# Chunk 0's order of loads and stores, and the turning of tokens on TensorE

### Which function is being tuned?

```python
xn = layernorm(x)                                # x: [16, 4096, 1024] float32
xx = shift(xn, 1 token)                          # zero ahead of the first
k = (xn*mk + xx*(1-mk)) @ Wk.T                   # the same for v and r, with their own mixes
s = (sigmoid(r) * wkv(decay, first, k, v)) @ Wo.T    # wkv: a stabilised scan over the tokens
h = gelu(lin(xn, fake_quant8(W_fc), b_fc, A_fc, B_fc))   # 1024 -> 4096, with a rank-16 branch
g = silu(lin(h, fake_quant8(W_proj), b_proj, A_proj, B_proj))
y = x + s * g
# fake_quant8: scale = max|W| / 127 over the whole matrix, then rounding to multiples of it
```

### What does the change do?

Seven things. (1) SyncE fetches all four token blocks ahead of the weights, blocks 2 and 3 into the buffer `first`; the casts of Wr wait for them. (2) The cast slabs of Wr, Wk and Wv are no longer stored in chunk 0; chunk 1 casts them again from the float32 inputs and stores them then. (3) The loads of W_proj in chunk 0 (`stage_proj`, `pass_pair`) are issued by ScalarE. (4) Every chunk's tokens are turned on TensorE and copied out by ScalarE; the transposing transfers go. (5) A row of `xn_ct` is padded by 2 elements in place of 16. (6) From chunk 1 on `middle2` and the first projection exchange banks. (7) In chunk 0 the projection of group 3 stands ahead of the first three outputs.

```diff
-XW = TC + 16
+XW = TC + 2
...
 def is_cast(n):
-    return n < 8 or (n < NSLAB and (n - 8) % 6 < 2)
+    if n < NSLAB:
+        return n < 8 or (n - 8) % 6 < 2
+    return n < NSLAB + 8 or (n < 2 * NSLAB and (n - NSLAB - 8) % 6 >= 4)
...
+        MOVED = {41: 1, 42: -1}
         def bank_a(n):
+            if n >= A_LEN:
+                n += MOVED.get(n % A_LEN, 0)
             return PA[:, (n % 4) * 512:(n % 4 + 1) * 512]
...
 # TensorE
                 def open_a(n):
-                    if n >= 4:
+                    if n >= A_LEN and n % A_LEN in (41, 42, 45):
+                        e.wait_ge(a_A, n - 3 + {41: 1, 42: -1, 45: 1}[n % A_LEN])
+                    elif n >= 4:
                         e.wait_ge(a_A, n - 3)
...
-                def turn(tb):
-                    e.wait_ge(v_xn, tb + 1)
+                def turn(c, tb):
+                    e.wait_ge(v_xn, 4 * c + tb + 1)
                     if tb >= 2:
-                        e.wait_ge(a_T, tb - 1)
+                        e.wait_ge(a_T, 4 * c + tb - 1)
+                    elif c > 0:
+                        e.wait_ge(v_e1, 8 * (c - 1) + 7 + tb)
...
                 middle2(0)
+                for tb in range(4):
+                    turn(1, tb)
                 magnitude(1)
                 project_first()
                 for g in range(3):
                     project_end(0, g)
+                project(0, 3)
                 for g in range(3):
                     output(0, g)
-                for g in range(3, 8):
+                project_end(0, 3)
+                output(0, 3)
+                for g in range(4, 8):
...
                     project(i, 0)
+                    if i + 1 < NCH:
+                        turn(i + 1, 0)
+                        turn(i + 1, 1)
                     middle2(i)
                     project(i, 1)
+                    if i + 1 < NCH:
+                        turn(i + 1, 2)
+                        turn(i + 1, 3)
...
 # VectorE, rounding of a slab in chunk 0
-                    e.wait_ge(q_st[n % RING], 16 * (n // RING))
+                    if kept(n) > 0:
+                        e.wait_ge(q_st[n % RING], kept(n))
...
                 largest_fc(1)
-                largest_fc(2)
                 for cb in range(CB):
                     mix(0, cb)
-                for s in (3, 4, 5, 6, 7, 0):
+                for s in (2, 3, 4, 5, 6, 7, 0):
                     largest_fc(s)
...
 # ScalarE
                 e.wait_ge(v_sc, 1)
+                pass_pair(0)
...
                         terms(0, db)
+                        stage_proj(db)
+                        if db < 6:
+                            pass_pair(db)
...
+                for tb in range(4):
+                    turned(1, tb)
                 inverse(0, 7)
...
                     inverse(i, 7)
+                    if ahead:
+                        turned(i + 1, 0)
+                        turned(i + 1, 1)
                     middle2(i)
+                    if ahead:
+                        turned(i + 1, 2)
+                        turned(i + 1, 3)
...
 # GpSimd
+                for s in range(2):
+                    e.wait_ge(q_x[s], 16 * 2)
                 for db in range(8):
                     cast_slab(slab_r(0, db), w_wr, db)
...
+                e.wait_ge(v_qd, 12)
+                for db in range(8):
+                    cast_slab(slab_r(1, db), w_wr, db)
+                for db in range(8):
+                    cast_slab(slab_k(1, db), w_wk, db)
+                    cast_slab(slab_v(1, db), w_wv, db)
...
 # SyncE
-                fetch_x(0, 0)
-                fetch_x(0, 1)
-                stage_fc(1)
-                stage_fc(2)
-                fetch_x(0, 2)
-                fetch_x(0, 3)
-                for s in range(3, 8):
+                for s in range(1, 8):
                     stage_fc(s)
                 e.wait_ge(v_xn, 4)
                 e.wait_ge(pe_T, 4)
                 stage_fc(0)
-                for db in range(8):
-                    keep_cast(slab_r(0, db), wr_s, db)
-                pass_pair(0)
                 for fb in range(4):
                     keep_fc(fb)
-                for s in range(8):
-                    keep_cast(slab_k(0, s), wk_s, s)
-                    keep_cast(slab_v(0, s), wv_s, s)
-                    if s < 7:
-                        for fb in range(4 * s + 4, 4 * s + 8):
-                            keep_fc(fb)
-                        stage_proj(s + 1)
-                    if s < 5:
-                        pass_pair(s + 1)
+                for s in range(7):
+                    for fb in range(4 * s + 4, 4 * s + 8):
+                        keep_fc(fb)
...
-                turn(1)
```

More of the change, by code:

```diff
@@ L71, in is_cast, with is_rounded, is_kept, kept @@
 def is_cast(n):
-    return n < 8 or (n < NSLAB and (n - 8) % 6 < 2)
+    if n < NSLAB:
+        return n < 8 or (n - 8) % 6 < 2
+    return n < NSLAB + 8 or (n < 2 * NSLAB and (n - NSLAB - 8) % 6 >= 4)
+def is_rounded(n):
+    return n < NSLAB and not is_cast(n)
+def is_kept(n):
+    return is_rounded(n) or (n >= NSLAB and is_cast(n))
 def landed(n):
-    if n < NSLAB:
-        return 16 * sum(1 for m in range(n % RING, n + 1, RING) if is_cast(m))
-    return 16 * (n // RING - NSLAB // RING + 1)
+    return 16 * sum(1 for m in range(n % RING, n + 1, RING)
+                    if is_cast(m) == is_cast(n) and not is_rounded(m))
+def kept(n):
+    return 16 * sum(1 for m in range(n % RING, n, RING) if is_kept(m))
 FC_REST = [fb for fb in range(FB) if fb % 4]
@@ L211, in build_nc @@
         q_hml = sem("q_hml"); q_wo = sem("q_wo")
-        q_T = [sem(f"q_T{cb}") for cb in range(CB)]
         q_stg = [sem(f"q_stg{s}") for s in range(8)]
@@ L260, in slab @@
                 def slab(n):
-                    if n < NSLAB and not is_cast(n):
+                    if is_rounded(n):
                         e.wait_ge(v_fq, 4 * ((n - 8) // 6) + (n - 8) % 6 - 1)
@@ L287, in middle @@
                     for cb in range(CB):
-                        if i > 0:
-                            e.wait_ge(q_T[cb], 64 * i)
-                        o = cb * XW + 16
+                        if i > 0 and cb == 0:
+                            e.wait_ge(a_T, 4 * (i + 1))
+                        o = cb * XW + 2
                         t = e.matmul(p, afc[:, cb * 128:(cb + 1) * 128],
@@ L411, in _ @@
                 for tb in range(4):
-                    turn(tb)
+                    turn(0, tb)
                 receive(0)
@@ L453, in _, with tokens @@
             def _(e):
+                def tokens(c, tb):
+                    if c == 0 and tb >= 2:
+                        return first[:, (tb - 2) * 1024:(tb - 1) * 1024]
+                    return xld[:, tb % 2 * 1024:(tb % 2 + 1) * 1024]
                 def stats(c, tb):
@@ L461, in stats @@
                         e.bn_stats(st[:, tb * 12 + half * 6:tb * 12 + half * 6 + 6],
-                                   xld[:, s * 1024 + half * 512:s * 1024 + half * 512 + 512]
+                                   tokens(c, tb)[:, half * 512:half * 512 + 512]
                                    ).then_inc(v_st, 1)
@@ L473, in normalise @@
                     m = 4 * c + tb
-                    s = tb % 2
                     e.wait_ge(a_rs, 2 * c + tb // 2 + 1)
@@ L479, in normalise @@
                         e.wait_ge(v_fq, 6)
-                    elif c > 1 and tb == 0:
-                        for cb in range(CB):
-                            e.wait_ge(q_T[cb], 64 * (c - 1))
+                    elif c > 1:
+                        e.wait_ge(pe_T, m - 3)
                     e.tensor_scalar(xnn[:, tb * 1024:(tb + 1) * 1024],
-                                    xld[:, s * 1024:(s + 1) * 1024],
+                                    tokens(c, tb),
                                     mv[:, 2 * tb:2 * tb + 1], rs[:, tb:tb + 1],
@@ L490, in previous @@
                     if c % 8 == 0:
-                        e.memset(xn3[:, :, 15:16], 0.0).then_inc(v_pv, 1)
+                        e.memset(xn3[:, :, 1:2], 0.0).then_inc(v_pv, 1)
                     else:
                         e.wait_ge(v_mv, 8 * c)
-                        e.tensor_copy(xn3[:, :, 15:16], xn3[:, :, 527:528]
+                        e.tensor_copy(xn3[:, :, 1:2], xn3[:, :, 513:514]
                                       ).then_inc(v_pv, 1)
@@ L499, in mix @@
                     o = cb * XW
-                    now, ago = xn_ct[:, o + 16:o + 528], xn_ct[:, o + 15:o + 527]
+                    now, ago = xn_ct[:, o + 2:o + 514], xn_ct[:, o + 1:o + 513]
                     d = num if cb % 2 == 0 else den
[L502 to L505, removed]
                     if cb == 0:
+                        e.wait_ge(a_T, 4 * (c + 1))
                         e.wait_ge(v_pv, c + 1)
@@ L794, in deviation, with turned @@
                                  scale=-0.5).then_inc(a_rs, 1)
-                def turned(tb):
-                    e.wait_ge(pe_T, tb + 1)
```

(73 more changed lines are left out.)

### What does the profiler show before the change?

How to read it: one execution, slowest core, us unless ns; L and a number is a source line. 1 busy time by engine, 2 the same in 40 slices (tenths; PEclk the granted TensorE clock), 3 DMA queues, 4 the chain that set the end, 5 groups by cost and what they waited for, 6 DMA issues and landing times.

```text
span 3010.5 us, 42802 instructions; the slowest of 8 cores (2994.0 to 3010.5 us)
## 1 busy us (share of the span) xinstructions
PE 2827.3 (94%) x13606; PEld 1247.6 (41%) x13606; DVE 1960.7 (65%) x2814; ACT 1397.8 (46%) x1843; POOL 37.3 (1%) x56
## 2 busy tenths in 40 slices
PE   0665899999999999999999999999999999999999
PEld 0222344444444444444444444444444444444444
DVE  4788567584866758486675848667484866758382
ACT  0556164461726446171644617164461716446271
POOL 1001100000000000000000000000000000000000
PEclk9877999999999999999999999999999999999999
DMA  9788453453535344352534435253453525344341
GB/s 263 182 230 214 119 161 95 130 148 106 159 86 164 92 131 147 108 162 81 165 98 132 139 108 158 85 164 98 125 148 108 160 82 165 93 137 127 108 122 46
DMA packets 267836, 402.26 MB, mean 134 GB/s; under 512 B 97889, under 2 KB 98018, under 8 KB 267618
## 3 DMA queue, kind: packets, MB, share of 16 engines
q1 hardware_dynamic: 261010, 385.11, 43.9%
q0 software_dynamic: 6608, 14.43, 2.7%
HBM read 344.60 MB, written 48.23 MB: 130 GB/s over the span
## 4 chain that ended last, share of the span: by engine, by line
PE 68%; DVE 17%; issue 7%; DMA 4%; ACT 2%; DVEq 1%; SPq 0%; POOL 0%; POOLq 0%; ACTq 0%
PE PA L342 29%; PE PA L323 15%; PE PV L406 7%; PE PA L281 7%; PE PK L281 3%; PE PV L281 3%; DMA wv_s<-ring 3%; DVE ext L544 2%; DVE ext L571 2%; DVE pm L617 1%; DMA xld<-xd 1%; DVE den L566 1%; DVE xr L568 1%; DVE xr L554 1%; DVE num L584 1%
## 5 line engine op out<-in xcount | busy, mean ns | idle before, releaser
L323 PE MATMUL PA<-xn_ct,ring 128*128 128x512 bf16 x4096 | 918.9, 383 | 60.2 <-DVE ring L669 59.5
L342 PE MATMUL PA<-wpj,h 128*128 128x512 bf16 x4000 | 883.8, 379 | 7.0 <-ACT h L861 7.0
L323 PEld LDWEIGHTS PA<-xn_ct,ring 128*128 128x128 bf16 x4096 | 403.4, 99 | 556.3 <-issue 84.3
L342 PEld LDWEIGHTS PA<-wpj,h 128*128 128x128 bf16 x4000 | 389.2, 98 | 485.0 <-issue 19.8
L826 ACT ACTIVATE xg<-PA,scl 128x512 f32<-128x512 f32 x128 | 86.2, 686 | 789.2 <-PE PA L351 777.8
L544 DVE TENSOR_TENSOR_SCAN ext<-vw,ext,PK 128x512 f32<-128x512 f32 x128 | 163.9, 1281 | 298.6 <-PE PK L281 279.9
L861 ACT ACTIVATE h<-PA,vec,scl 128x512 bf16<-128x512 f32 x512 | 356.6, 776 | 1.6
L599 DVE TENSOR_TENSOR xg<-xg,PV 128x512 f32<-128x512 f32 x128 | 87.7, 685 | 311.3 <-PE PV L406 253.3
L861 ACT ACT_TABLE_LOAD x128 | 164.2, 1283 | 222.2 <-PE PA L329 221.3
L281 PE MATMUL PA<-xr,ring 128*128 128x512 bf16 x1024 | 225.2, 381 | 28.5 <-DVE xr L516 28.5
L406 PE MATMUL PV<-wo,sr 128*128 128x512 bf16 x1024 | 241.8, 382 | 8.1 <-DMA wo<-w_wo 8.1
(11 more groups left out here) (109 smaller groups left out, 2262.8 us busy)
## 6 DMA issues: line engine op xcount, KB each, us to landing
ring<-wfc_s SPq DMA_DIRECT2D x480, 256.0 KB, 2.9
xld<-xd SPq DMA_DIRECT2D x64, 512.0 KB, 5.6
xg<-xd SPq DMA_DIRECT2D x128, 256.0 KB, 3.0
y<-xg SPq DMA_DIRECT2D x128, 256.0 KB, 2.9
ring<-wr_s SPq DMA_DIRECT2D x120, 256.0 KB, 7.4
ring<-wk_s SPq DMA_DIRECT2D x120, 256.0 KB, 3.0
ring<-wv_s SPq DMA_DIRECT2D x120, 256.0 KB, 2.7
stg<-w_wfc SPq DMA_DIRECT2D x8, 2048.0 KB, 31.4
```

The costliest lines, as they stand in the source:

```text
L323: t = e.matmul(p, w[:, cb * 128:(cb + 1) * 128], xn_ct[:, o:o + 512], start=(cb == 0), stop=False)
L342: e.matmul(p, h[:, fb * 512 + tb * 128:fb * 512 + (tb + 1) * 128], wpj[:, o:o + 512], start=(fb == 0), stop=False)
```

### How long did it take before?

| | before |
|---|---|
| time, median of 3 runs | 3011.61 us (3009.41 to 3012.16) |
| time of the profiled execution | 3012.07 us |
| its span, slowest core (all 8) | 3010.5 us (2994.0 to 3010.5) |
| TensorE (PE) busy | 2827.3 us, 94% |
| VectorE (DVE) busy | 1960.7 us, 65% |
| ScalarE (ACT) busy | 1397.8 us, 46% |
| chain that ended last | PE 68%, DVE 17%, issue 7%, DMA 4% |
| DMA moved | 402.26 MB; hardware queue 43.9% of 16 engines' span |

### What happened to the run time?

About level: a run takes 0.19% more time than it did.

The changed kernel takes 3016.61 us (median of 20 runs) beside 3011.14 us. The ratio is 1.0019, 95% interval 1.001 to 1.0028, so it is some 3 to 8 us slower. The profiled execution took 3018.07 us.

A forecast was written before the change was run, and what follows sets the result against it. TensorE was taken to set the time from chunk 1 on: steady part 28 us slower, chunk 1's casts 5 us more, 25 us saved in chunk 0, about 8 us slower. Forecast 3020 us, 8 in 10 between 2990 and 3045.

The forecast's parts named there:

- three outcomes: Whole kernel's time against the kernel before: faster 0.30, within 0.2% 0.20, slower 0.50.
- The turns: TensorE, 14 chunks: 32 added transposes a chunk are paid in full, 33 us, with 46 as the bad end.
- the prediction's way to a faster kernel: Transposes at half their measured pitch (23 us), loop at VectorE's work, chunk 0 saves 40 us: about 2990 us; faster 0.30.
- The bank swap: Steady chunks on TensorE: the 1.5 us wait for the gelu ends, about 0.35 us a chunk, 5 us in all.
- The start of chunk 0: Before the first scale: tokens arrive first, the closing maxima (21.72 us) mostly follow the loads, about 19 us saved.
- The rounding loop: Chunk 0: the store wait goes, but VectorE is near full and projection weights must land within a pass; 3 us saved.
- The tail of chunk 0: End of chunk 0: four more copies ahead of ScalarE's last inverse cost some 4 us.
- The projection of group 3 ahead of the outputs: Chunk 0's outputs: it covers most of the wait for wo, whose transfer is 11.36 us on the chain; 7 us saved.
- The casts in chunk 1: Chunk 1: its casts double their reads, a likely small loss of 5 us.
- 25 were expected: Chunk 0 in sum: 25 us saved, from its start, rounding loop and group 3's projection, less the tail's loss.

### Why was the prediction right, and where its terms were off?

The change made the kernel 0.19% slower (ratio 1.0019, 1.001 to 1.0028), for one reason above all: it put the turning of every chunk's tokens on TensorE, which was busy without a break from chunk 1 on. With the turns put back on the transposing transfers (and the rows padded by 16 elements again) and the rest of the change left in, the kernel took 0.9908 (0.9884 to 0.9932) of the time before, about 2983 us; so the other parts together gain some 28 us, and the turns with the narrow rows cost some 33. Of these, 1.92 us a chunk in chunks 2 to 14 make 25.0; chunk 1 is 3.7 us shorter without them, and the end of chunk 0 another 3.7.

The prediction of 3020 us had this mechanism: nothing is won by clearing the DMA queues, and each added TensorE instruction is paid. Of its three outcomes 0.19% falls just inside the middle one, within 0.2%, which it gave 0.20, and not in slower, which it gave 0.50. Its terms, with measured means of the cores:

- **The turns, taken as 33 us for 14 chunks.** Measured 1.92 us a chunk, 27 us for 14, of which the groups of turns themselves are 1.78 us a chunk. The prediction had a group of 16 at 1.86 us, read after 20 us of idle time, and guessed less behind matmuls; behind matmuls a group takes 0.89 to 0.99 us. The guess went the right way and not far enough. Half the pitch was in fact the prediction's way to a faster kernel; that needed 40 us from chunk 0 beside it, which gave 17.2.
- **The narrow rows of the turned tokens, not in the sum.** The 32 matmuls of an expansion take 7.11 us with the narrow rows and the turns, 7.07 with neither: some 0.3 us a chunk, whose cause stays open.
- **The bank swap, taken as 5 us gained.** With the old banks alone put back each chunk took 0.36 us more in one execution, 5.0 us for 14 chunks. Right.
- **The start of chunk 0, taken as 19 us gained.** The first magnitude came 11.1 us earlier (95.84 us, 106.98 before). The maxima did vanish behind the loads as forecast: 21.72 us of them closed this stage before, 4.43 us after. The step that failed is that nothing was counted for the end of the loads: the last transfer of W_fc landed at 90.9 us, 6.5 us later than before, because the first casts of Wk and Wv now run amid it. With the cast slabs stored in chunk 0 again, which holds these casts back, it landed at 84.8 us. So 17.3 us of maxima less 6.5 us of load are about the 11.1 us.
- **The rounding loop, taken as 3 us.** The loop, from the first to the eighth expansion of chunk 0, became 3.5 us shorter, but as the difference of two larger terms. With SyncE issuing the loads of W_proj again and the rest of the change left in, the loop took 126.74 us, 11.6 less than before; letting ScalarE issue them takes 8.1 of these back. The prediction had named the second: issued after ScalarE's terms, the pairs of W_proj blocks had to land within a pass. They did not always; VectorE waited 8.5 us for them (mean of the cores), 0.9 us with SyncE issuing.
- **The tail of chunk 0, taken as 4 us lost.** It grew by 7.2 us, from 23.80 to 30.96. The prediction priced the four copies ahead of ScalarE's last inverse, but not what they wait for: chunk 1's turns, which stand on TensorE behind `middle2` (the first product of the projection's rank-16 branch) and so behind the last gelus. With the loads of W_proj issued by SyncE again these turns and copies still made the tail 30.89 us. It also put the last load of W_proj at nothing. Without the turns 3.4 us of growth remain; the chain there shows that load, which took 17.67 us.
- **The projection of group 3 ahead of the outputs, taken as 7 us.** From the first output to chunk 1 it now takes 8.7 us less, and the first output itself comes 1.0 us sooner after the second magnitude. TensorE's wait for `wo`, the output's weights, fell from 8.1 to 0.5 us on the slowest cores. No run undoes this part alone.
- **The casts in chunk 1, taken as 5 us.** With the casts stored in chunk 0 again chunk 1 took 2.15 us less. In the changed kernel TensorE waits there 0.4 to 3.0 us on each core for the first slabs of W_fc, with the casts stored in chunk 0 on none. Without the turns, but with the casts, chunk 1 took 175.14 us, only 0.3 above the chunks behind it, and with SyncE issuing the loads 177.24, 0.45 above. Why the casts cost less there is open.

Chunk 0 gave 17.2 us where 25 were expected, and the chunks behind it took 3.7 + 17.9 = 21.6 us where 33 were. Both sides were put too high by much the same, so that the difference came out near is partly luck.

On the DMA side the Trainium skill, "DMA: Bandwidth & Descriptors", section "Issuing engines are not separate DMA queues", says that transfers issued by different engines end on the same 16 DMA engines and interleave. The runs agree: with the loads of W_proj issued by ScalarE, the stores of the casts, put back on SyncE, still raised VectorE's wait for those loads from 8.5 to 12.8 us (mean of the cores).

### What carries over to other kernels?

Work that a bound engine is given in every pass is paid in every pass: 1.9 us a chunk took back all that the other edits had gained, and TensorE had not waited for the transfers it replaced. When a change bundles parts, cut the timeline at the same marks in each run and undo one part at a time; a stage that hardly moves (here the loop, 3.5 us) can hide a gain and a loss of two to three times its size. Before a load is moved to another engine's queue, look at what that engine waits for just ahead of the issue. The two undoings that each made this kernel faster, of the turns and of ScalarE's issue, were not run together. When a wait is taken away (here that of the casts for the stores), look at what the freed transfers will run beside.

### What did the runs show of the hardware that was not expected?

- The same 16 TensorE transposes of 128x128 bf16 took 1.86 us after 20 us without TensorE work and 0.89 to 0.99 us, start to next start, between groups of matmuls: 56 to 62 ns each. The records list a granted clock of 1.00, the 2.4 GHz level, in both stretches, so they don't tell what doubled the time. In the tail of chunk 0 eight of them took 0.98 us, much the same pace as the slow group, in a stretch listed at 0.50, the 1.2 GHz level; one takes up to 314 ns there and in the slow group, 219 ns in the fast ones. That the slow group ran at the lower level too is likely, but not shown.
- The Trainium skill, "TensorE: Matmul & The Clock Gate", section "Part 4: PE-mode transpose", gives about 275 ns for one in a kernel; taken that way 32 would cost 8.8 us a chunk, an estimate that the measured 1.92 us rules out for transposes in a row. The row of the turns here lists 219 ns for one from start to end, but the next starts 56 to 62 ns after it.
- Taking the 480 transposing transfers out didn't speed up TensorE's matmuls: 32 matmuls of the projection take 7.07 us with the turns on either side, and those that read `xn_ct` 7.11 us after and 7.07 before.
